# Second-layer products of three of eight experts with whole fp32 operands, two of them weighted ahead and summed in PSUM

### What does this kernel compute?

```python
x = x + attention(layernorm(x))              # linear attention, 16 heads; not touched
t = layernorm(x)                             # 512 tokens x 128 on each core
logits = t @ router_w.T                      # 8 experts, the best 2 with a softmax -> combine (T x 8)
hmid = gelu(einsum('th,efh->etf', t, w1) + b1)   # E=8, F=256: two chunks of 128
y = einsum('etf,ehf->eth', hmid, w2) + b2
x = x + einsum('eth,te->th', y, combine)     # every expert is computed for all tokens
```

### Which lines change?

- Experts 0, 6 and 7 are no longer split in the second layer: one GELU each, and their second-layer products take fp32 hidden values and the fp32 weights (w2 of these three is not split either). The first layers stay split.
- Experts 6 and 7 are weighted ahead of the second layer by VectorE (which writes them to SBUF), and their products are summed in two PSUM banks, one for each half of the tokens, at the end. Their bias terms join the weighted outputs of experts 3 and 2.
- The transpose of the router's weights moves behind the first chunk of expert 3's first layer; expert loads come in the order 0, 1, 2, 6, 7, 3, 4, 5.
- Scale of the last tile of the second norm: from ScalarE to VectorE, so that the load of the GELU table stands ahead of it. The upper copy and remainder of the second token half go behind the router's first maxima, whose scratch moves from PSUM to SBUF.
- GpSimd takes two chunk remainders (not four) and all six additions; the last one was VectorE's.

```diff
-    LO_ON_POOL = [(2, 1), (3, 1), (4, 1), (5, 1)]
+    LO_ON_POOL = [(4, 1), (5, 1)]
+    AHEAD_WEIGHED = [6, 7]
+    WHOLE = [0] + AHEAD_WEIGHED
+    SPLIT = [e for e in range(E) if e not in WHOLE]
+    BIAS_JOINS = {6: 3, 7: 2}
+    W2_PARTS = [(1, 2), (2, 4), (4, 6)]
...
-        y_ps = [bank[b] for b in (4, 7, 4, 7, 4, 7, 6, 3, 1)]
+        y_ps = [bank[b] for b in (7, 4, 7, 4, 7, 4, 1)]
+        sum_ps = [bank[6], bank[3]]
...
-        LOADS = [0, 1, 2, LAST, 3, 4, 5, 6]
+        LOADS = [0, 1, 2, 6, 7, 3, 4, 5]
... GpSimd
-            lo(2, 1)
-            lo(3, 1)
             add(0)
             lo(4, 1)
             add(1)
             lo(5, 1)
-            for e in range(2, E - 2):
+            for e in range(2, 6):
                 add(e)
... ScalarE
-            act.wait_ge(s["rstd2_done"], 2)
-            norm2(3)
             A.preload_act_table_set(GELU_TABLES)
...
             def gelu0(h):
                 act.wait_ge(s["h_done"], h + 1)
                 for c in range(FC):
-                    upper = A.activation(hidden_hi[:, 0, c, cols(2 * h, 2)], h0_ps[h][c], ACT.Gelu, bias=bias)
-                    whole = A.activation(h0_ps[h][c], h0_ps[h][c], ACT.Gelu, bias=bias)
+                    last = A.activation(hidden_whole[:, 0, c, cols(2 * h, 2)], h0_ps[h][c], ACT.Gelu, bias=bias1(0, c))
...
-            for i, c in chunks[FC:-FC]:
+            for i, c in split_chunks:
                 gelu(i, c)
+            for i in AHEAD_WEIGHED:
+                for c in range(FC):
+                    gelu_in_place(i, c)
... VectorE
             norm2(2)
+            norm2(3)
             router_logits(2)
...
             sorted_logits = step(last)
+            dve.wait_ge(s["xn2T_done"], 2)
+            V.tensor_copy(xn2_hi[:, cols(2, 2)], xn2T_ps[1]).then_inc(s["xn2_hi_done"], 1)
+            normed_lo(1)
...
             V.tensor_scalar(combineT[:, :], combT_ps, 0.5, None, ALU.mult).then_inc(s["combT_done"], 1)
-            lo0(0)
             V.tensor_tensor(acc[:, :], x1T_ps[:, :], x_boT[:, :], ALU.add).then_inc(s["added"], 1)
-            lo0(1)
             lo(1, 0)
             lo(1, 1)
             lo(2, 0)
+            lo(2, 1)
             lo(3, 0)
             weigh(0)
+            lo(3, 1)
             lo(4, 0)
             weigh(1)
             lo(5, 0)
             weigh(2)
-            last_bias()
-            lo(6, 0)
+            weigh_hidden(6, 0)
+            weigh_hidden(6, 1)
+            join_bias(7)
             weigh(3)
-            lo(6, 1)
-            weigh_hidden(0)
-            weigh_hidden(1)
+            join_bias(6)
+            weigh_hidden(7, 0)
+            weigh_hidden(7, 1)
             weigh(4)
-            lo(LAST, 0)
             weigh(5)
-            lo(LAST, 1)
-            weigh(6)
-            dve.wait_ge(s["weighed"], LAST)
-            dve.wait_ge(s["added"], LAST)
-            V.tensor_tensor(acc[:, :], acc[:, :], weighted_y[:, LAST - 1, :], ALU.add).then_inc(s["added"], 1)
             finish(0)
             finish(1)
... TensorE, in hidden_products
-                    if i >= 3 and (i - 3, c) in LO_ON_POOL:
+                    if i == 3 or (i > 3 and (i - 3, c) in LO_ON_POOL):
                         pe.wait_ge(s["gelu_done"], (i - 3) * FC + c + 1)
...
+                    if (i, c) == (3, 0):
+                        pe.wait_ge(s["combine_done"], 1)
+                        T.transpose(combT_ps, combine[:, :, :].rearrange("p e j -> p (e j)"), ident[:, :]).then_inc(s["combT_ps_done"], 1)
+            def whole_output():
+                pe.wait_ge(s["combT_done"], 1)
+                pe.wait_ge(s["w2_in"], 16)
+                pe.wait_ge(s["gelu_done"], 2)
+                for c in range(FC):
+                    last = T.matmul(y_ps[0][:, :], w2_sb[:, chunk(0, c)], hidden_whole[:, 0, c, :], start=(c == 0), stop=(c == FC - 1))
+                last.then_inc(s["y_done"], 1)
...
+            def summed_output(i, h):
+                t = cols(2 * h, 2)
+                for c in range(FC):
+                    pe.wait_ge(s["hidden_weighed"], AHEAD_WEIGHED.index(i) * FC + c + 1)
+                    last = T.matmul(sum_ps[h][:, t], w2_sb[:, chunk(i, c)], hidden_whole[:, WHOLE.index(i), c, t],
+                                    start=(i == AHEAD_WEIGHED[0] and c == 0), stop=(i == LAST and c == FC - 1))
...
             for i in range(3, E):
                 hidden_products(i, cols(0, OWN))
-                output_products(i - AHEAD)
-            for n in range(E - AHEAD, len(OUTPUTS)):
-                output_products(n)
+                if i == AHEAD:
+                    whole_output()
+                else:
+                    split_output(i - AHEAD)
+            for i in WEIGHED_AFTER[E - AHEAD:]:
+                split_output(i)
+            for i in AHEAD_WEIGHED:
+                summed_output(i, 0)
+                summed_output(i, 1)
```

More of the change, by code:

```diff
@@ L43, in attention_moe_program @@
     AHEAD = 3
-    COMBINE_AT = 2
     W_PARTS = 4
     WARM = 6
-    LO_ON_POOL = [(2, 1), (3, 1), (4, 1), (5, 1)]
+    LO_ON_POOL = [(4, 1), (5, 1)]
     WX = P + E
+    AHEAD_WEIGHED = [6, 7]
[3 more added lines that the diff above has]
+    W2_PARTS = [(1, 2), (2, 4), (4, 6)]
     with ExitStack() as ctx:
@@ L123, in attention_moe_program @@
         tanh_gaps = sb("tanh_gaps", [P, OWN, E])
+        scratch = sb("scratch", [P, 6, OWN, E])
         combine = sb("combine", [P, E, OWN])
@@ L128, in attention_moe_program @@
         hidden = sb("hidden", [P, len(LO_ON_POOL), HW])
-        hidden_hi = sb("hidden_hi", [P, E, FC, HW], F32R)
-        hidden_lo = sb("hidden_lo", [P, E, FC, HW], F32R)
+        hidden_whole = sb("hidden_whole", [P, len(WHOLE), FC, HW])
+        hidden_hi = sb("hidden_hi", [P, len(SPLIT), FC, HW], F32R)
+        hidden_lo = sb("hidden_lo", [P, len(SPLIT), FC, HW], F32R)
         combine_all = sb("combine_all", [P, E, HW])
-        weighted_y = sb("weighted_y", [P, E - 1, HW])
+        weighted_y = sb("weighted_y", [P, E - len(AHEAD_WEIGHED), HW])
         acc = sb("acc", [P, HW])
@@ L139, in attention_moe_program @@
         woT_sb = w_attn_sb[:, 2 * D:3 * D]
+        top8, at_least, above, gap1, key8, chosen = [scratch[:, n, :, :] for n in range(6)]
         wqc, wvc = wqvc[:, 0:D], wqvc[:, D:2 * D]
@@ L152, in attention_moe_program @@
         xn2T_ps = [bank[7][:, 0:2 * P], bank[7][:, 2 * P:4 * P]]
-        scratch = bank[7][:, 0:6 * OWN * E].rearrange("p (n j e) -> p n j e", j=OWN, e=E)
-        top8, at_least, above, gap1, key8, chosen = [scratch[:, n] for n in range(6)]
         combT_ps = bank[7][0:E * OWN, 0:P]
@@ L159, in attention_moe_program @@
         LAST = E - 1
-        OUTPUTS = [(e, slice(0, HW)) for e in range(E - 1)]
-        OUTPUTS += [(E - 1, slice(h * HW // 2, (h + 1) * HW // 2)) for h in range(2)]
-        y_ps = [bank[b] for b in (4, 7, 4, 7, 4, 7, 6, 3, 1)]
+        WEIGHED_AFTER = [e for e in range(E) if e not in AHEAD_WEIGHED]
+        y_ps = [bank[b] for b in (7, 4, 7, 4, 7, 4, 1)]
+        sum_ps = [bank[6], bank[3]]
         NAMES = """x_own_in x_other_in wk_in w_attn_in small_in w1_in w2_in
@@ L174, in attention_moe_program @@
             w1_lo_done w2_lo_done
-            h_done gelu_done hi_done hidden_weighed lo_dve lo_pool y_done weighed bias_base added  halves_first halves_second out_stored""".split()
+            h_done gelu_done hi_done hidden_weighed lo_dve lo_pool y_done weighed sum_done added  halves_first halves_second out_stored""".split()
         s = {n: sem(n) for n in NAMES}
         w1_hi_done = [sem(f"w1_hi_done{n}") for n in range(W_PARTS)]
-        w2_hi_done = [sem(f"w2_hi_done{n}") for n in range(W_PARTS)]
+        w2_hi_done = [sem(f"w2_hi_done{n}") for n in range(len(W2_PARTS))]
         comb_in = [sem(f"comb_in{e}") for e in range(E)]
+        bias_base = {e: sem(f"bias_base{e}") for e in BIAS_JOINS.values()}
         pairs = [range(OWN // 2), range(OWN // 2, OWN)]
@@ L185, in attention_moe_program, with part2 @@
         EXPERTS_PER_PART = E // W_PARTS
-        chunks = [(i, c) for i in range(E) for c in range(FC)]
-        LOADS = [0, 1, 2, LAST, 3, 4, 5, 6]
+        EXPERT = FC * P
+        split_chunks = [(i, c) for i in SPLIT for c in range(FC)]
+        LOADS = [0, 1, 2, 6, 7, 3, 4, 5]
         def part(n):
             return slice(n * WP, (n + 1) * WP)
+        def part2(n):
+            return slice(W2_PARTS[n][0] * EXPERT, W2_PARTS[n][1] * EXPERT)
         def cols(j, n=1):
@@ L198, in nth @@
         def nth(i, c, on_pool):
-            return sum(((k in LO_ON_POOL) == on_pool) for k in chunks if k <= (i, c))
+            return sum(((k in LO_ON_POOL) == on_pool) for k in split_chunks if k <= (i, c))
         def wait_lo(eng, i, c):
@@ L285, in _, with lower_weights @@
             g.tensor_scalar(x_boT[:, :], xT_sb[:, 0:HW], wk_sb[:, D:D + 1], None, ALU.add).then_inc(s["x_boT_done"], 1)
[L287 to L290, removed]
+            def lower_weights(whole, hi, lo, hi_done, lo_done, t):
```

(118 more changed lines are left out.)

### What did one profiled run look like?

How to read it: one execution, slowest core, us unless ns; L and a number is a source line. 1 busy time by engine, 2 the same in 40 slices (tenths; PEclk the granted TensorE clock), 3 DMA queues, 4 the chain that set the end, 5 groups by cost and what they waited for, 6 DMA issues and landing times.

```text
span 49.1 us, 796 instructions; the slowest of 8 cores (48.1 to 49.2 us)
## 1 busy us (share of the span) xinstructions
PE 42.0 (86%) x235; PEld 34.8 (71%) x235; DVE 32.0 (65%) x109; ACT 32.2 (65%) x71; POOL 34.6 (70%) x47
## 2 busy tenths in 40 slices
PE   1999989999999978999928999999999999968000
PEld 1899749999788943999814887887788778847000
DVE  2305984970056668769689750923799999996910
ACT  3600777563637885999999999999999944500000
POOL 1820069999999999999999509199999487487000
PEclk9999999999999999999999999999999999999999
DMA  0099898999500000000000025238996000000033
GB/s 0 22 278 284 131 192 227 293 360 380 247 7 13 0 0 0 0 0 7 0 0 13 8 87 158 102 122 295 292 375 243 25 13 0 0 0 0 7 112 102
DMA packets 2501, 5.40 MB, mean 110 GB/s; under 512 B 288, under 2 KB 960, under 8 KB 2240
## 3 DMA queue, kind: packets, MB, share of 16 engines
q1 hardware_dynamic: 2496, 5.34, 34.6%
HBM read 5.06 MB, written 0.28 MB: 109 GB/s over the span
## 4 chain that ended last, share of the span: by engine, by line
ACT 40%; PE 34%; DVE 9%; issue 4%; POOLq 3%; POOL 3%; DVEq 1%
ACT hidden_hi L421 15%; ACT bank L423 9%; PE bank L680 5%; ACT hidden L423 5%; PE bank L715 4%; PE bank L722 4%; ACT hidden_hi L430 3%; PE bank L694 3%; ACT bank L431 3%; POOLq L51 3%; POOL acc L319 3%; DVE bank L605 3%; PE bank L683 3%; ACT bank L445 2%; PE bank L758 2%
## 5 line engine op out<-in xcount | busy, mean ns | idle before, releaser
L289 POOL TENSOR_TENSOR w_lo<-w_sb,w_hi 128x512 fp32r<-128x512 f32 x8 | 10.2, 1278 | 0.6
L421 ACT ACTIVATE hidden_hi<-bank,smalls_sb 128x512 fp32r<-128x512 f32 x12 | 9.5, 794 | 0.0
L319 POOL TENSOR_TENSOR acc<-acc,weighted_y 128x512 f32<-128x512 f32 x6 | 7.8, 1294 | 1.9 <-DVE weighted_y L625 1.0
L809 PE MATMUL bank<-xn_hi,w_hi 128*128 128x256 f32 (+1 forms) x22 | 7.8, 355 | 1.3 <-DVE hidden_lo L610 1.2
L618 DVE TENSOR_TENSOR hidden_lo<-bank,hidden_hi 128x512 fp32r<-128x512 f32 x10 | 6.7, 678 | 2.9 <-ACT bank L423 2.9
L810 PE MATMUL bank<-xn_hi,w_lo 128*128 128x256 f32 (+1 forms) x22 | 7.3, 333 | 0.0
L813 PE MATMUL bank<-xn_lo,w_hi 128*128 128x256 f32 (+1 forms) x22 | 7.1, 332 | 0.0
L313 POOL TENSOR_TENSOR hidden_lo<-hidden,hidden_hi 128x512 fp32r<-128x512 f32 x4 | 5.2, 1288 | 2.8 <-ACT hidden L423 2.8
L839 PE MATMUL bank<-hidden_hi,w_hi 128*128 128x512 f32 (+1 forms) x18 | 6.6, 372 | 0.0
L840 PE MATMUL bank<-hidden_hi,w_lo 128*128 128x512 f32 (+1 forms) x18 | 6.6, 370 | 0.0
L809 PEld LDWEIGHTS bank<-xn_hi,w_hi 128*128 128x128 f32 x22 | 4.1, 188 | 2.9 <-DVE hidden_lo L610 1.9
(11 more groups left out here) (126 smaller groups left out, 91.5 us busy)
## 6 DMA issues: line engine op xcount, KB each, us to landing
combine_all<-combine_dram SPq DMA_DIRECT2D x8, 256.0 KB, 8.4
w_sb<-w1T SPq DMA_DIRECT2D x1, 1024.0 KB, 8.7
w_sb<-w2T SPq DMA_DIRECT2D x1, 1024.0 KB, 10.7
x_sb<-x_tok SPq DMA_DIRECT2D x2, 256.0 KB, 3.5
out<-acc SPq DMA_DIRECT2D x2, 128.0 KB, 1.8
w_attn_sb<-w_attn SPq DMA_DIRECT2D x1, 192.0 KB, 4.9
smalls_sb<-smalls SPq DMA_DIRECT2D x1, 80.0 KB, 5.2
wk_sb<-wkT SPq DMA_DIRECT2D x1, 64.5 KB, 3.8
```

The source lines that it names most:

```text
L289: g.tensor_tensor(lo[:, part(n)], whole[:, part(n)], hi[:, part(n)].bitcast(F32), ALU.subtract)\
L319: g.tensor_tensor(acc[:, :], acc[:, :], weighted_y[:, e, :], ALU.add).then_inc(s["added"], 1)
L421: A.activation(hidden_hi[:, i, c, :], h, ACT.Gelu, bias=bias).then_inc(s["hi_done"], 1)
L809: T.matmul(dst, w1_hi[:, chunk(i, c)], xn2_hi[:, t], start=True, stop=False)
```

### What were the times without the change?

| | before |
|---|---|
| time, median of 3 runs | 51.51 us (51.01 to 51.57) |
| profiled execution, its own time | 50.95 us |
| its span on the slowest core | 49.2 us (cores 48.1 to 49.2) |
| granted TensorE clock, all cores | 0.987 to 1.0 |
| busy: PE, ACT, DVE, POOL | 42.0, 32.2, 32.0, 34.6 us |
| L421 GELU to fp32r, 128x512 | x12, mean 794 ns |
| L423 GELU to fp32 in PSUM, 128x512 | x8, mean 770 ns |
| L430, L431 the same on 128x256 (expert 0) | x4 and x4, means 470 and 446 ns |
| L416 load of the GELU table | 1.28 us, from 21.40 |
| L319 GpSimd addition of one expert, 128x512 | x6, mean 1294 ns |
| L625 VectorE weighing of one output | x7, mean 738 ns |

### What happened to the run time?

The kernel now needs 3.8% more time.

| | before | after |
|---|---|---|
| time, median of 4 runs | 51.53 us (51.01 to 51.57) | 53.47 us (53.10 to 54.19) |
| ratio after / before, undisturbed runs | | 1.038 (95% interval 1.027 to 1.049) |
| profiled execution: span of the slowest core (all cores) | 49.2 us (48.1 to 49.2) | 51.4 us (49.4 to 51.4) |
| busy on the core of each page: PE, ACT, DVE, POOL | 42.0, 32.2, 32.0, 34.6 us | 43.2, 28.2, 32.6, 29.5 us |
| granted TensorE clock, all cores | 0.987 to 1.0 | 0.988 to 1.0 |

The change made the kernel 1.9 us slower; 1.0 us faster was forecast. ScalarE and GpSimd have less to do, and the end comes later all the same.

The account below looks back on a forecast made before the run. TensorE was taken to bound the kernel from expert 3's first product to the last: 1.5 us less idle, 1.0 us more fp32 work, and the closing addition 1.0 us earlier, giving 50.5 us, range 49.9 to 51.3.

Parts of the forecast that it names:

- tanh would still wait for the gaps: Routing on ScalarE: the early table load and saved GELUs are off the path; ScalarE only gets 0.9 us ahead.
- charged 0.1 us for it: Second token half: its upper copy and remainder, now behind the maxima, may start that half 0.1 us later.
- the 1.5 us of idle TensorE ahead of expert 3: Front: waits of 0.97 and 0.22 us for expert 0's remainder, plus pipeline restarts, 1.5 us together, go.
- an fp32 product of 512 columns: Back, second layer: some 0.87 us against 0.70 for three split products; three experts of two chunks cost TensorE 1.0 us more.
- the end would be TensorE's and GpSimd's together at 45: End: GpSimd's sums ready at 44.9, level with TensorE; closing addition at about 45.1 instead of 46.12, 1.0 us earlier.
- VectorE's last two weighings: End: starting at about 41.6 and 42.3, they start GpSimd's sums of 1.3 us each, ready at 44.9.
- strongest way to slower: Later weight loads stall VectorE between remainders; 1.5 us idle returns, 1.0 us of fp32 stays: 52.2 us; over 1% slower 0.10.

### Why was the prediction wrong?

The main cause of the 1.9 us is that the router's scratch moved from PSUM to SBUF. The small VectorE operations of the routing then had both inputs in SBUF and waited for GpSimd's running weight splitting: 1.00, 0.63 and 1.28 us for operations of 0.19. That made tanh 2.0 us late, ScalarE is one unbroken run of GELUs from there, and the end came late with it. With the scratch in SBUF but GpSimd at rest the operations took 0.18 us; and the kernel before, given nothing but the scratch in SBUF, took 55.7 us instead of 50.9. With the scratch back in PSUM and the transpose of the router's weights ahead of expert 3 again, the changed kernel was level with the one before (ratio 1.005, 1.000 to 1.010, instead of 1.038).

The scratch alone gives back only a part of it: with nothing else put back (but the order of the maxima, which it forces) the ratio was 1.020 (1.007 to 1.033). The second cause stands behind the first. The loads of the spread weights start behind the moved transpose, and once tanh is in time VectorE waits for them. The traces show both, as the median of the eight cores in each (us; distances from the start of the first router logits):

| kernel | first GELU on expert 1 | closing addition (all cores) | VectorE's waits for the loads, in sum |
|---|---|---|---|
| before | 5.57 | 25.95 (25.93 to 26.96) | 0 to 1.1 |
| changed | 6.97 | 27.82 (27.78 to 28.93) | 0 to 2.9 |
| changed, scratch in PSUM | 4.86 | 26.80 (26.23 to 27.93) | 1.2 to 3.9 |
| the same, transpose ahead of expert 3 | 4.86 | 25.87 (25.69 to 26.65) | 0 to 2.0 |
| the same, loads taken early | 4.86 | 25.69 (25.68 to 25.73) | 0 |
| changed, loads taken early | 6.84 | 27.66 (27.06 to 27.82) | 0 |

On every core of the changed kernel and its variants that waits for no load, the closing addition comes 20.8 us after that GELU, wherever the GELU lies; in the kernel before it was 20.4. So the 1.87 us by which the changed kernel's closing addition is late are 1.4 us of a later GELU and 0.45 us of a longer way from it to the end.

The Trainium skill states the contention in SBUF — State Buffer, "Who interferes with whom": a VectorE instruction with two SBUF inputs contends with a GpSimd instruction that reads SBUF, and the second to issue blocks until the first is done, while one with at most one SBUF input does not, outside the modes that use both ports. The trace agrees: the 128x32 product of scratch and rank, both in SBUF, lasted from 24.04 to 25.32 us beside a GpSimd instruction from 23.95 to 25.27, and the same operation with one input in PSUM took 0.19 us.

Point by point:

- The prediction said that tanh would still wait for the gaps but ScalarE would get 0.9 us ahead. This is the step that failed. ScalarE's first GELU on expert 1 came 6.84 us after the first logits on the profiled slowest core, not 4.7, against 5.57 before: 1.3 us behind. The prediction read where the maxima moved and charged 0.1 us for it; it did not ask what the new place of the scratch did to each operation. With the scratch in PSUM that GELU comes at 4.86, 0.7 us ahead.
- It said that the 1.5 us of idle TensorE ahead of expert 3 would go. They do go once the routing is in time: with the scratch in PSUM and the transpose ahead, expert 3's products and expert 0's fp32 products follow without a gap, from 24.4 to 27.2 us. In the changed kernel 0.97 us of new idle time stood in their place, for the late router weights.
- It said that an fp32 product of 512 columns costs 0.87 us and the three experts 1.0 us more on TensorE. Right: 0.86 us measured, and 0.45 for 256 columns.
- It said that the end would be TensorE's and GpSimd's together at 45, 1.0 us sooner. This term was mis-sized even with the routing in time. With scratch in PSUM, the transpose ahead and the loads off the path, the closing addition comes 25.70 us after the first logits, against 25.94 before: 0.24 us sooner, and the time is 0.4% over the one before, not 2% under it. TensorE is done at 44.8 us there and GpSimd's last addition at 45.5; the end hangs on VectorE's chain behind expert 6's GELU. VectorE's last two weighings, put at 41.6 and 42.3, start at 42.3 and 42.9 on the same clock (41.97 and 42.6 in a trace whose first logits come 0.32 us sooner). In that chain the second joining of a bias term, which has two SBUF inputs, takes 1.16 us beside a GpSimd addition and 0.74 where no addition runs: the same contention again.
- Its strongest way to slower was late weight loads that stall VectorE, at 52.2 us. The mechanism exists: with the scratch alone put back every core waits for the loads, and the closing addition comes 1.1 us later (26.80) than with the loads off the path (25.69). But it is not needed to make the changed kernel slow: with the loads taken early, from rows of an input, that kernel kept its whole loss (52.48 us against 50.66, ratio 1.038).

What stays open: what the place of the transpose is worth in time by itself (the two ratios, 1.020 and 1.005, have overlapping intervals); why the ratio of the changed kernel did not fall with its loads taken early, although a wait for a load had put its slowest core 1.1 us behind in the profile; and why the kernel with scratch, transpose and loads all put right takes 0.4% more than the one before while its closing addition comes 0.2 us sooner in the profile.

### What carries over to other kernels?

When a diff moves a small tile between PSUM and SBUF, list the VectorE operations that now have both inputs in SBUF and look at what GpSimd runs beside them: here each could last as long as GpSimd's instruction, whatever its own size. A chain of such operations ahead of an engine that then runs without a gap is paid in full at the end. A load named by the chain of waits is a suspect only: take it off the path and time it. And look again after the first cause is mended, since a second one may stand behind it.

### What did the runs show of the hardware?

- A 128x32 VectorE operation of 0.18 us with both inputs in SBUF lasted up to 1.30 us beside a GpSimd instruction of 1.3 us. Operations that began in the 0.1 us between two GpSimd instructions were not stretched, so the cores of one execution differ in which operation of the chain pays, and tanh came 5.19 us after the first logits on one core of the changed kernel and 6.00 to 6.15 on the others.
- A 128x512 VectorE operation with two SBUF inputs (the joining of a bias term) took 0.74 to 0.75 us alone. Begun during a GpSimd addition it took 0.91 to 1.16 us, and ended 0.55 us behind that addition's end in each of six traces.
- TensorE's clock: with the scratch in SBUF in the kernel before, after idle stretches of 2.71 and 0.97 us with one transpose between them, the granted clock was 0.50 from 29.5 to 35 us and a 512-column step 0.43 us instead of 0.23. It cost about 2.5 us (an estimate from 13 such steps), as much again as the 2.5 us by which TensorE had been idle longer than in the kernel before.
- Eight 256 KB broadcast loads, sent one behind the other, landed 3.1 to 10.8 us after their issue in the changed kernel and 3.2 to 8.9 us before; why they took longer stays open.
